# An expert's unit of 216 token slots in place of 224

### Which function is being tuned?

```python
x = hidden_states.reshape(-1, 512)             # 1600 tokens, layer-normed
route = sigmoid(x @ router_w)                  # 8 experts
max_ind = argmax(route, axis=1)
max_prob = take_along_axis(route, max_ind[:, None], axis=1)
for e in range(8):
    mask = (max_ind == e)[:, None]
    h = silu(x @ gate_w[e]) * (x @ up_w[e])    # 512 -> 1024
    out = out + where(mask, h @ down_w[e], 0.0)  # 1024 -> 512
out = out * max_prob
x = x + tanh(g_ffn[0]) * out
```

### What does the change do?

The capacity of a unit becomes 216; the row tiles, the length of each expert's list of slots, the thresholds for further units and every slice of tokens follow from it.

```diff
-    CAP = 224
+    CAP = 216
     TT = 2
     TR = CAP // TT
     BLOCKS = -(-T // CAP)
     SLOTS = BLOCKS * CAP
     MORE = E * (BLOCKS - 1)
     UNITS_MAX = E + (T - E) // CAP
```

### Where does the old version spend its time?

The page is one execution under the profiler, slowest core; times in us unless marked ns, Lnnn a source line. Parts: engine busy times, 40 slices in busy tenths (PEclk is TensorE's granted clock), DMA queues, the critical chain, the costliest instruction groups (busy, mean ns, idle before and its releaser), DMA issues.

```text
span 494.9 us, 11482 instructions
## 1 busy us (share of the span) xinstructions
PE 466.8 (94%) x3921; PEld 394.7 (80%) x3921; DVE 366.6 (74%) x707; ACT 309.4 (63%) x877; POOL 174.2 (35%) x220
## 2 busy tenths in 40 slices
PE   6968989999999989899999999999999999999994
PEld 6856777877787767578888898988888888889893
DVE  3757677755966598776878878788787877887873
ACT  1667767766776666553666666666566756666661
POOL 7154524732276249463322213222232122320121
PEclk9998999999999999999999999999999999999998
DMA  8720111320033027707577777767867697677651
GB/s 234 184 68 19 46 40 35 101 85 19 2 101 85 19 62 213 188 15 193 151 226 251 225 243 223 250 207 245 273 191 237 200 291 235 220 228 247 187 181 33
DMA packets 59424, 77.36 MB, mean 156 GB/s; under 512 B 5612, under 2 KB 41034, under 8 KB 59384
## 3 DMA queue, kind: packets, MB, share of 16 engines
q1 hardware_dynamic: 54328, 66.92, 45.2%
q0 software_dynamic: 5056, 9.93, 6.7%
HBM read 67.76 MB, written 10.34 MB: 158 GB/s over the span
## 4 chain that ended last, share of the span: by engine, by line
PE 61%; DVE 12%; issue 10%; ACT 6%; POOL 5%; DMA 3%; DVEq 0%; ACTq 0%; SPq 0%; POOLq 0%
PE bank L1888 9%; PE gate_banks L2556 8%; PE up_banks L2556 8%; PE bank L1890 8%; PE bank L1889 8%; PE gate_banks L2558 4%; PE up_banks L2558 4%; PE bank L2001 3%; ACT pr L851 3%; DMA xt<-in_x 2%; PE bank L2011 2%; POOL xn L527 2%; ACT gu_hi L801 1%; PE gate_banks L1988 1%; POOL pn L546 1%
## 5 line engine op out<-in xcount | busy, mean ns | idle before, releaser
L1133 DVE TENSOR_TENSOR gu_lo<-staging,gu_hi 128x1024 fp32r<-128x1024 f32 x64 | 78.2, 1222 | 17.1 <-ACT gu_hi L801 16.4
L546 POOL TENSOR_TENSOR pn<-pr,inv 100x400 f32<-100x400 f32 x64 | 54.3, 854 | 84.7 <-DVE inv L1390 64.9
L2556 PE MATMUL gate_banks<-x_hl,gu_hi 128*128 128x448 f32 x256 | 83.4, 378 | 0.5 <-DVE x_hl L1133 0.5
L2556 PE MATMUL up_banks<-x_hl,gu_hi 128*128 128x448 f32 x256 | 82.9, 376 | 0.0
L801 ACT ACTIVATE gu_hi<-staging 128x1024 fp32r<-128x1024 f32 x64 | 67.2, 1052 | 4.8 <-DMA staging<-in_L_ffn_gate_w 3.2
L2558 PE MATMUL up_banks<-x_hl,gu_lo 128*128 128x224 f32 x256 | 68.2, 266 | 0.0
L2558 PE MATMUL gate_banks<-x_hl,gu_lo 128*128 128x224 f32 x256 | 68.2, 266 | 0.0
L801 ACT ACTIVATE wkv_hi<-qT 128x448 fp32r<-128x448 f32 x32 | 18.5, 578 | 69.7 <-DVE qT L1849 69.7
L2556 PEld LDWEIGHTS gate_banks<-x_hl,gu_hi 128*128 128x128 f32 x256 | 48.1, 188 | 6.2 <-DVE x_hl L1133 0.9
L2556 PEld LDWEIGHTS up_banks<-x_hl,gu_hi 128*128 128x128 f32 x256 | 48.1, 188 | 4.3
L1888 PE MATMUL bank<-wq_hi,wkv_hi 128*112 128x512 f32 x128 | 50.6, 396 | 0.8 <-DVE wkv_lo L1133 0.7
(11 more groups left out here) (298 smaller groups left out, 1107.2 us busy)
## 6 DMA issues: line engine op xcount, KB each, us to landing
staging<-in_L_ffn_gate_w SPq DMA_DIRECT2D x32, 512.0 KB, 5.7
staging<-in_L_ffn_up_w SPq DMA_DIRECT2D x32, 512.0 KB, 6.7
staging<-in_L_ffn_down_w SPq DMA_DIRECT2D x32, 512.0 KB, 4.2
x_rows<-x SPq DMA_DIRECT2D x8, 800.0 KB
xr<-in_x SPq DMA_DIRECT2D x16, 200.0 KB
xt<-in_x SPq DMA_DIRECT2D x3, 768.0 KB
staging<-in_L_xattn_Wq SPq DMA_DIRECT2D x1, 1024.0 KB, 7.9
x<-in_L_xattn_Wout SPq DMA_DIRECT2D x1, 1024.0 KB, 11.3
```

The source lines that it names most:

```text
L546: nc.gpsimd.tensor_tensor(pn[0:S, (c * NT + n) % DEEP], pr[0:S, n % 2], inv[0:S, n % HP].unsqueeze(2).to_broadcast([S, HP, S]), ALU.mult). ...
L1133: return nc.vector.tensor_tensor(dst, src, hi.bitcast(F32), ALU.subtract)
L2556: nc.tensor.matmul(pair[:, m, 0:2 * CAP], gu_hi[:, s, w, k, r], x_hl[:, :, k, 0:CAP], start=k == 0, stop=False, skip_group_check=True)
```

### How long did it take before?

| | before |
|---|---|
| median time of 3 runs | 498.67 us |
| this profiled execution's span | 494.9 us |
| TensorE busy | 466.8 us (94%) |
| TensorE weight load busy | 394.7 us (80%) |
| VectorE busy | 366.6 us (74%) |
| ScalarE busy | 309.4 us (63%) |
| GpSimd busy | 174.2 us (35%) |
| TensorE's share of the chain that ended last | 61% |

### What was predicted before the run?

The prediction took TensorE to bound the expert stage, with eight units kept. Shorter gate and up streams would save about 5.5 us, taken as 5.0: 498.67 - 5.0 = 493.7 us, range 491.5 to 498.0 us.

### Did it help?

Run time stayed within half a per cent, down by 0.46%.

The changed kernel took 496.3 us (median of 22 runs) where the kernel before took 498.07 us in the same comparison: a ratio of 0.9954, 95% interval 0.9935 to 0.9974. Of 498.07 us that is 2.3 us less, between 1.3 and 3.2. (The executions of either kernel scatter over 6 and 7 us: the two medians lie 1.8 us apart, the two means, 496.05 and 498.27 us, 2.2.)

What follows compares the result with a forecast made beforehand.

Steps and rivals of the forecast that it cites:

- TensorE sets the pace in the expert stage: Expert stage, last half of the span: TensorE is busy all 30.00 us of a window, so shortening its stream shortens the time.
- A pair of matmuls, 24 columns shorter, saves 10.8 ns: Gate and up products: 24 columns fewer at 0.45 ns each, over 512 pairs about 5.5 us; 5.0 us taken.
- If the short matmul is held by the weight load behind it: Alternative for gate and up pairs: only 16 columns count, saving 3.7 us; no chance of its own given.
- Weights, splits and transfers stay as they are: Expert stage: weights, their splits and their transfers are unchanged by the edit; no time was assigned to them.
- The sum: Whole kernel: 498.67 us less 5.0 us saved in the expert stage gives 493.7 us.
- the chance of 0.64: Whole kernel: the chance given to ending faster by over 0.5%.
- the chance of 0.08: Whole kernel: the chance given to ending within 0.5% of the time before.
- A ninth unit if an expert has 217 tokens or more: Expert stage: an expert with 217 to 224 tokens adds some 31 us, about 524 us; slower by over 0.5% had 0.28.

### Why was the prediction right in its direction and in its range, and gave twice the gain?

The main cause of the measured 2.3 us: the shorter stream of tokens saves 3.5 to 3.9 us on TensorE, all of it through the 16 columns fewer of the long matmul, and part of that, 0.4 us in one profile and 3.1 in another, is lost again because TensorE then catches up with the arrival of the weights.

- *TensorE sets the pace in the expert stage, and the shorter token stream shortens the time.* Right. With the streams alone shortened, the gate and up matmuls took 155.8 us in all, as in the changed kernel (155.6 and 155.9 in two profiles); with everything but the streams changed they took 159.5, as before (159.4). In the times the shortened streams alone show no gain (a ratio of 0.9988, 0.9955 to 1.0021): in the profile of that kernel 4.8 us went elsewhere, as told below.
- *A pair of matmuls, 24 columns shorter, saves 10.8 ns (0.45 ns a column), 5.5 us over 512 pairs, and 5.0 us was taken.* This is the term that failed. A pair went from 0.318 to 0.310 us, about 7.5 ns, or 3.8 us. In one execution with eight lengths side by side, 448 and 216 columns took 0.3160 us, no less than 448 and 224 (0.3157), while 432 and 224 took 0.3083. The price of a column held (0.45 ns forecast, 0.44 measured on the long matmuls); it was put on eight columns that cost nothing.
- *If the short matmul is held by the weight load behind it, only 16 columns count, 3.7 us.* The prediction had this as its alternative, and it is what the lengths show: down to 176 columns the short matmul's length did not count. The starts of the weight loads bear it out: from the load that begins with the short matmul to the next load it is 0.108 to 0.109 us at all eight lengths, while the other step of a pair goes from 0.207 to 0.164 us with the long columns. A load of another width was not run. The Trainium skill, "TensorE: Matmul & The Clock Gate", section "LDWEIGHTS (loading the stationary operand)", has a load take its column count divided by 1.2 in ns, which for the 128 columns here is 107 ns as an estimate; the trace agrees with its 108 to 109 ns from load to load.
- *Weights, splits and transfers stay as they are,* and so were given no part in the sum. They stayed, but their slack did not. Where a down product or the next gate begins, TensorE lost 0.7 us over the stage before the change and 1.1 and 3.8 us in two profiles after it, as ScalarE's waits for weights rose from 3.2 us to 5.8 and 8.6. With the streams alone shortened it lost 4.8 us, with everything but the streams changed 0.4. With half of each weight block transferred, the waits for weights were gone from 285 us on, with VectorE as busy as before; and from the third unit on the kernel with 216 slots took 2.8 us less than the one with 224, as much as its streams are shorter there. Before 285 us 2.9 us of such waits were left, and two joints lost 1.5 us. What one execution loses differs by more than 2 us, and why the weights come later in one than in another stays open.
- *The sum.* The stream gain of about 3.7 us, less the 0.4 to 3.1 us that the two profiles lost more than before, is 0.6 to 3.3 us in the expert stage; the times gave 2.3 us, between 1.3 and 3.2. The 496.3 us lie inside the range of 491.5 to 498.0, which was wide enough for gains from 0.7 to 7.2 us; the gain, 0.46%, is just under the 0.5% to which the chance of 0.64 was given, so what came had the chance of 0.08.
- *A ninth unit if an expert has 217 tokens or more, about 524 us.* It didn't come: there are 256 gate matmuls as before, eight units.

### What carries over to other kernels?

Take the price of a column from two lengths of each matmul that changes, not from the length and time of another: where a weight load stands before every matmul, the columns of a short matmul can be free, and the gain lies in the long ones alone. When the busiest engine is made faster, read the waits for the transfers that feed it as well, even where their share of busy time is only 0.72: a transfer that came in time by a little then ends in a wait at the next joint. If one execution can run several sizes side by side, their prices come out to some 2 ns in 310, where the timed runs of 12 executions here were uncertain by 0.3% of the whole kernel, 1.6 us.

### What did the runs show of the hardware?

- In pairs of a long and a short matmul with a 128-column weight load before each, the short one's columns were free between 176 and 224: a pair was 0.3157 us at 448 and 224 and 0.3160 at 448 and 216. From the load that begins with the short matmul to the next load it was 0.108 to 0.109 us at every length. The Trainium skill, "TensorE: Matmul & The Clock Gate", section "Back-to-back issue gap", says that both the load and the matmul set the spacing; the trace agrees: of the two steps of a pair one kept the load's 0.108 to 0.109 us, and the other followed the long matmul (0.207 us at 448 columns, 0.164 at 352).
- The two profiled executions of the changed kernel differ by 3.0 us in the expert stage (254.6 and 257.6) at equal stream time (155.6 and 155.9), by what TensorE lost at the joints (1.1 and 3.8 us), at a granted clock of 1.00 from 250 to 490 us in both.
- The expert stage began at 231.0 us in the profiles before and after the change, at 233.3 in the second profile of the same changed kernel, and at 231.2 to 235.0 in those of the other kernels; why was not traced. So a single span does not tell what a change of 2 to 3 us in a later stage is worth.
